# Inverse roots of two layer norms: a power on GpSimd in place of a bit trick and Newton steps

## What was changed

Every inverse root, (variance + 1e-5) to the power -0.5 for eight tiles at once, is worked out by GpSimd in two instructions: an addition and a power of two tensors. Before, VectorE made a first guess from the bits, and three Newton steps followed, on GpSimd for the first group of each norm and on VectorE for the second. The root of the first norm's second group comes after the sums of the first group's exponentials in GpSimd's order; that of the second norm's second group comes after the sixth scatter, with the two operations of the shift.

```diff
-        def refine(E, link, dst, v, y):
-
-            for step in range(3):
-                link(E.tensor_tensor(y, v, dst, ALU.mult))
-                if E is nc.vector:
-                    link(E.scalar_tensor_tensor(y, y, -0.5, dst, ALU.mult, ALU.mult))
-                    last = E.scalar_tensor_tensor(dst, y, 1.5, dst, ALU.add, ALU.mult)
...
+            link(G.memset(minus_half[:], -0.5))
...
-            tiles = slice(0, GT)
-            pool.wait_ge(guess1_done, 1)
-            refine(G, link, rstd1[:, tiles], ve[:, tiles], newton[:, tiles]).then_inc(norm1_known, 1)
-            pool.wait_ge(norm1_known, 1)
-
+            def inverse_root(dst, var):
+
+                link(G.tensor_scalar(ve[:, 0:GT], var, EPS, None, ALU.add))
+                return G.tensor_tensor(dst, ve[:, 0:GT], minus_half[:], ALU.pow)
+
+            def norm1(g):
+                tiles = slice(g * GT, (g + 1) * GT)
+                pool.wait_ge(var1_known, g + 1)
+                inverse_root(rstd1[:, tiles], mv1[:, tiles, 1]).then_inc(norm1_known[g], 1)
+                pool.wait_ge(norm1_known[g], 1)
+
+            def norm2(g):
+                tiles = slice(g * GT, (g + 1) * GT)
+                pool.wait_ge(var2_known, g + 1)
+                link(inverse_root(rstd2[:, tiles], mv2[:, tiles, 1]))
+                link(G.tensor_tensor(shift2[:, tiles], mv2[:, tiles, 0], rstd2[:, tiles], ALU.mult))
+                G.tensor_scalar(shift2[:, tiles], shift2[:, tiles], -1.0, None, ALU.mult).then_inc(norm2_known[g], 1)
+                pool.wait_ge(norm2_known[g], 1)
+
+            norm1(0)
             for g in range(GROUPS):
+                if g:
+                    norm1(g)
                 pool.wait_ge(exp_done, g + 1)
...
-            pool.wait_ge(guess2_done, 1)
-            link(refine(G, link, rstd2[:, tiles], ve[:, tiles], newton[:, tiles]))
...
+            norm2(0)
...
+                        if g == 0 and k == 0 and i == NORM2_AT:
+                            norm2(1)
...
-                if g == 0:
-                    dve.wait_ge(norm1_known, 1)
+                dve.wait_ge(norm1_known[g], 1)
...
             statistics1(0)
             statistics1(1)
-            norm1(0)
             statistics1(2)
             softmax(0)
             statistics1(3)
-            norm1(1)
             softmax(1)
             residual(0)
             statistics2(0)
-            norm2(0)
...
             statistics2(1)
-            norm2(1)
             choose(1)
```

More of the change, by code:

```diff
@@ L35 @@
 TAKEN = -3.0e38
-RSQRT_MAGIC = float(0x5F3759DF)
 ROW = 132
@@ L40 @@
 PEELED = 5
+NORM2_AT = 5
 BESIDE = (2, 2, 1, 1)
@@ L122, in build @@
         rstd2 = sb("rstd2", [P, TILES])
-        ve = sb("ve", [P, TILES])
-        newton = sb("newton", [P, TILES])
+        ve = sb("ve", [P, GT])
+        minus_half = sb("minus_half", [P, GT])
         x2 = sb("x2", [P, TILES, D])
@@ L228, in build @@
         ident_done = sem("ident_done")
-        guess1_done = sem("guess1_done")
-        norm1_known = sem("norm1_known")
-        guess2_done = sem("guess2_done")
+        var1_known = sem("var1_known")
+        norm1_known = [sem(f"norm1_known{g}") for g in range(GROUPS)]
+        var2_known = sem("var2_known")
         norm2_known = [sem(f"norm2_known{g}") for g in range(GROUPS)]
@@ L439, in _ @@
                 pool.wait_ge(sums_known, g + 1)
-            pool.wait_ge(guess2_done, 1)
-            link(refine(G, link, rstd2[:, tiles], ve[:, tiles], newton[:, tiles]))
-            link(G.tensor_tensor(shift2[:, tiles], mv2[:, tiles, 0], rstd2[:, tiles], ALU.mult))
-            G.tensor_scalar(shift2[:, tiles], shift2[:, tiles], -1.0, None, ALU.mult).then_inc(norm2_known[0], 1)
+            norm2(0)
             for g in range(GROUPS):
@@ L846, in _, with statistics @@
             V = nc.vector
[L849 to L859, removed]
+            def statistics(src, mv, tiles, known=None):
                 for i in tiles:
@@ L864, in statistics @@
                     last = V.bn_aggr(mv[:, i, :], stat[:, i, :])
-                link(last)
+                if known is not None:
+                    last.then_inc(known, 1)
+                else:
+                    link(last)
             def statistics1(q):
                 dve.wait_ge(ld_x[q], 16)
-                statistics(x_tile, mv1, range(q * QT, (q + 1) * QT))
-            def norm1(g):
-                tiles = slice(g * GT, (g + 1) * GT)
-                if g == 0:
-                    guess(rstd1[:, tiles], mv1[:, tiles, 1], ve[:, tiles]).then_inc(guess1_done, 1)
-                else:
-                    rsqrt(rstd1[:, tiles], mv1[:, tiles, 1], newton[:, tiles], ve[:, tiles])
+                statistics(x_tile, mv1, range(q * QT, (q + 1) * QT), (var1_known if q % QG == QG - 1 else None))
             def softmax(g):
@@ L904, in statistics2 @@
                 dve.wait_ge(x2_done, QG * (g + 1))
[L905 to L914, removed]
+                statistics(lambda i: x2[:, i, :], mv2, range(g * GT, (g + 1) * GT), var2_known)
             def wide(a):
@@ L988, in plan_blocks @@
                 link(V.tensor_scalar(count_i[:], counts, float(P - 1), None, ALU.add))
-                dve.wait_ge(norm2_known[0], 1)
-                gate_exponents(0)
-                gate_exponents(1)
+                for g in range(GROUPS):
+                    dve.wait_ge(norm2_known[g], 1)
+                    gate_exponents(g)
                 link(V.tensor_scalar(nblk_i[:], count_i[:], P.bit_length() - 1, None, ALU.logical_shift_right))
```

## The program it belongs to

```python
def _layernorm(x, axis=-1, eps=1e-05):
    m = jnp.mean(x, axis=axis, keepdims=True)
    v = jnp.var(x, axis=axis, keepdims=True)
    return (x - m) / jnp.sqrt(v + eps)
...
x = x + _L0_xattn_ref(_layernorm(x), ctx, ctx, w_q, w_k, w_v, 1)
x = x + _L0_ffn_ref(_layernorm(x), shared_w1, shared_w2, experts_w1, experts_w2, gate_w)
...
# attention: softmax(mask(q k^T / sqrt(128))) v
# ffn: shared = silu(x w1^T) w2^T
top_k_gates, top_k_idx = jax.lax.top_k(x_flat @ gate_w.T, 2)
top_k_gates = jax.nn.softmax(top_k_gates, axis=1)
# out = shared + sum over the two chosen experts of gate * silu(x w1_e^T) w2_e^T
```

## Baseline

| | us |
|---|---|
| median of 3 runs | 162.85 (162.51 to 167.22) |
| the profiled execution | 161.31 |
| its span, first to last instruction | 159.5 |
| TensorE matmul busy | 137.4 (86%) |
| VectorE busy | 88.7 (56%) |
| ScalarE busy | 60.5 (38%) |
| GpSimd busy | 90.2 (57%) |

### One profiled run, no edit

How to read it: one execution, slowest core, us unless ns; L and a number is a source line. 1 busy time by engine, 2 the same in 40 slices (tenths; PEclk the granted TensorE clock), 3 DMA queues, 4 the chain that set the end, 5 groups by cost and what they waited for, 6 DMA issues and landing times.

```text
span 159.5 us, 4179 instructions
## 1 busy us (share of the span) xinstructions
PE 137.4 (86%) x1121; PEld 123.2 (77%) x1122; DVE 88.7 (56%) x382; ACT 60.5 (38%) x109; POOL 90.2 (57%) x145
## 2 busy tenths in 40 slices
PE   6889649999999986979999999999999999998000
PEld 6458549976894955879999999999999999938000
DVE  6588895779568831544444554444444445247370
ACT  3237235778646930223332222223333222241320
POOL 5554547367777777774677764445555554440420
PEclk9999977999999999999999999999999999999955
DMA  5999993001113332333222222222122221182861
GB/s 181 336 380 292 390 425 146 0 21 56 63 51 88 107 102 87 85 89 85 51 51 85 79 79 58 68 70 67 53 67 66 67 67 48 36 236 86 251 234 35
DMA packets 16878, 19.29 MB, mean 121 GB/s; under 512 B 2515, under 2 KB 13910, under 8 KB 16608
## 3 DMA queue, kind: packets, MB, share of 16 engines
q1 hardware_dynamic: 14592, 14.87, 29.9%
q0 software_dynamic: 2272, 4.27, 8.1%
HBM read 12.80 MB, written 6.78 MB: 123 GB/s over the span
## 4 chain that ended last, share of the span: by engine, by line
PE 50%; POOL 14%; DMA 11%; DVE 10%; issue 6%; ACT 3%; SPq 1%; DVEq 0%; POOLq 0%
PE bank L707 20%; PE bank L695 20%; POOL routed L454 12%; DMA acts_sb<-acts 3%; DMA picked<-y_sb,goes_to 3%; DMA acts_sb<-picked 3%; PE bank L689 3%; DVE stat L861 2%; ACT sent L775 2%; DMA xg<-routed 1%; PE bank L593 1%; PE bank L493 1%; PE bank L520 1%; PE bank L556 1%; PE bank L542 1%
## 5 line engine op out<-in xcount | busy, mean ns | idle before, releaser
L828 ACT ACTIVATE hT<-bank 128x512 f32<-128x512 f32 x39 | 23.3, 597 | 56.9 <-PE bank L695 56.9
L707 PE MATMUL bank<-w_sb,hT 128*128 x312 | 41.4, 276 | 0.0
L695 PE MATMUL bank<-xgT,w_blk 128*128 128x128 f32 x312 | 41.2, 275 | 0.0
L454 POOL DMA_INDIRECT routed<-sent,place x32 | 31.9, 996 | 12.2 <-issue 8.5
L707 PEld LDWEIGHTS bank<-w_sb,hT 128*128 128x128 f32 x312 | 38.0, 192 | 0.2
L695 PEld LDWEIGHTS bank<-xgT,w_blk 128*128 128x128 f32 x312 | 38.0, 192 | 0.0
L473 POOL DMA_INDIRECT picked<-y_sb,goes_to x24 | 23.6, 982 | 21.2 <-DVE y_sb L1069 20.9
L1069 DVE COPY y_sb<-bank 128x128 f32<-128x128 f32 x24 | 7.0, 291 | 24.5 <-PE bank L707 24.5
L467 POOL DMA_INDIRECT picked<-y_early,goes_to x15 | 15.1, 1007 | 6.4 <-DVE y_early L1065 3.2
L639 PEld LDWEIGHTS bank<-w_sb,h_sb 128*128 128x128 f32 x128 | 14.7, 192 | 3.5 <-issue 2.0
L1058 DVE COPY w_blk<-w_sb 128x512 f32 x39 | 16.7, 428 | 0.1
(11 more groups left out here) (150 smaller groups left out, 156.4 us busy)
## 6 DMA issues: line engine op xcount, KB each, us to landing
w_sb<-w_cols SPq DMA_DIRECT2D x2, 2048.0 KB, 14.5
xg<-routed SPq DMA_DIRECT2D x39, 66.0 KB, 1.9
acts_sb<-acts SPq DMA_DIRECT2D x4, 512.0 KB, 5.8
acts_sb<-picked SPq DMA_DIRECT2D x8, 256.0 KB, 4.0
acts_sb<-acts SPq DMA_DIRECT2D x4, 256.0 KB, 6.3
routed<-empty_row SPq DMA_DIRECT2D x15, 66.0 KB, 2.7
out_rows<-acc SPq DMA_DIRECT2D x3, 256.0 KB, 2.6
w_sb<-w_cols SPq DMA_DIRECT2D x2, 256.0 KB, 7.4
```

Source lines behind the costliest of these rows:

```text
L454: G.indirect_dma_start(routed, bass.IndirectOffsetOnAxis(place[:, i, k:k + 1].bitcast(U32), 0), sent[:, i, k, :], None).then_inc(sent_high ...
L695: last = mm(ps_hT[u][:, c * P:(c + 1) * P], w1_blk[:, u, c * P:(c + 1) * P], xgT[:, u, :], start=True, stop=True)
L707: last = mm(ps_yb[u][:, 0:D], hT[:, u, c * P:(c + 1) * P], w2_sb[:, bass.ds(e, 1), c, :].rearrange("p a d -> p (a d)"), start=(c == 0), st ...
L828: A(hT[:, u, :], ps_hT[u][:], ACT.Silu).then_inc(hT_done, 1)
```

## Measured

The edit cost 3.0% of the run time.

The change made the kernel slower: 167.62 us in the median of four runs (167.37 to 170.21). Against the kernel before the ratio is 1.030, with a 95% interval of 1.026 to 1.034. Runs of both kernels scatter by several microseconds, the longer ones mostly at a lower mean granted clock of TensorE, and the ratios in this document leave out runs more than 1.5% above the fastest of their kernel, where the medians take in all. A fourth run of the kernel before took 166.28 us; with it its median would be 164.56 us. The profiled executions took 167.37 us after (span 165.6) and 161.31 us before (span 159.5), so this pair differs by 6.1 us where the ratio makes 4.9 us of 162.85.

A forecast was written before the change was run, and what follows sets the result against it. Two serial stretches were taken to bound the kernel: the second group's score scaling behind its root, and GpSimd's 32 scatters feeding TensorE. Net +0.1 us plus twice a 0.6 us power gave +1.3 us: 164.1 us, between 161.8 and 168.0.

The forecast's parts named there:

- the likeliest case: Whole kernel: a time within 2% of the kernel before, given a chance of 0.71.
- the power, 0.6 us: GpSimd's inverse root: one power estimated at 0.6 us from plain operations of 0.20 us and several passes more of arithmetic.
- 0.1 us plus twice the power: Both second roots together: net delay of +0.1 us plus twice the power, put at +1.3 us.
- 1.0 us less the power: Second group's score scaling: 18.9 us plus the power against 19.91 us, a gain of 1.0 us less the power.
- 1.1 us plus the power: Second norm's second root, moved into the row of scatters: three plain operations, the power and small gaps.
- A delay of the scatters moves the end one for one: GpSimd's scatters feeding TensorE's blocks: any delay reaches the end in full; an advance pays at most about 0.8 us.
- its scaling no longer waited: First group's score scaling: its 0.29 us wait for a root goes, since that root comes sooner.
- left the path: Second norm's first root: no longer on the critical path, as it has until after 31 us.
- The rival of a power of 3 us: Power done element by element on GpSimd, 3 us each: about 169 us; slower by over 2% had chance 0.24.

## Afterwards

### Why the prediction was wrong

The prediction was 164.1 us, within 2% of the kernel before; it took 167.62 us, 3.0% slower: 4.9 us more by the ratio, where 1.3 us more was forecast. The range (161.8 to 168.0) held it, the likeliest case didn't.

- **Main cause.** The power on GpSimd takes 1.67 us for 128 x 8 elements, where a plain operation of the same shape takes 0.20 us. Two of the four powers stand on the way to the scatters, GpSimd's 32 indirect stores that bring the rows to the experts: one between the first group's sums and the scaling of the second group's scores, one between the sixth and the seventh scatter. With a plain operation with constants in each power's place (which leaves out the root itself) and nothing else altered, the ratio to the kernel before fell from 1.030 (1.026 to 1.034) to 1.0045 (0.992 to 1.017). Twice 1.47 us is 2.9 us. Repeated beside each other on another chip, the ratio was 1.018 (1.006 to 1.029) against 1.034 (1.018 to 1.049); these intervals overlap, and about half of the loss stayed, so a part that comes from the order of the operations isn't excluded. The 1.47 us at each of the two places is read from the traces; how much of the whole time it explains is less sure.
- **The step that failed: the term "the power, 0.6 us".** The prediction had no row for it and took several plain operations' arithmetic for its size. The form of the sum, 0.1 us plus twice the power, held in its parts: VectorE's scaling of the second group's scores was forecast at 1.0 us less the power and came 0.61 us late in the kernel that changed only the first norm (1.67 less 1.0 is 0.67); the root among the scatters was forecast at 1.1 us plus the power and took 2.85 us. With 1.67 us in it the sum gives 3.4 us, 166.3 us.
- **The term that was missing: TensorE's clock.** "A delay of the scatters moves the end one for one" is too little. TensorE's wait for the rows of the fifth expert block grew from 0.83 to 4.69 us, and the granted clock behind it was 0.56 for 3.6 us, which is mostly half clock. From that block's first product to the last one of the 39 blocks it took 70.86 us instead of 69.55, 1.3 us more. The other executions on record agree: this stretch took 69.3 to 69.6 us in the four without low clock behind the wait (the kernel before, the first norm alone, and two with the wait filled with products of the identity) and 70.9 to 72.1 us in the seven with it. In whole runs it doesn't show: where the wait was filled with 18 products the clock stayed at 1.00, but the kernel took 171.75 us (ratio 1.062) against 170.42 us (1.042) for the change beside it. So what the low clock costs in the median isn't shown.
- **The first norm's half.** Its late root also lengthens TensorE's wait for the second group's exponentials from 3.45 to 4.35 us. Half clock follows that wait in the kernel before, too, for under 4 us (22.2 to 25.7 us). In three executions of the unaltered change TensorE then ran at half clock from under 4 to 12.4 us, and the first scatter came 13.6 to 17.9 us after the second scaling, against 12.97 us before. With the first norm alone changed the kernel took 165.22 us (ratio 1.014, 1.001 to 1.027), with the second alone 167.29 us (1.031, 1.019 to 1.043).
- **What held.** The first norm's first root was early and its scaling no longer waited (GpSimd had it at 11.4 us, VectorE wanted it at 13.2). The second norm's first root (30.2 us) left the path; ScalarE came to it at 32.9 us. VectorE lost 7.4 us of work, and no run shows a gain from that: it only waited longer for GpSimd (4.77 us at the second scaling), and with plain operations in the powers' places the kernel still wasn't faster than before.
- **The rival of a power of 3 us** had the place and the direction right and nearly twice the size: 169 us. Whether the power is worked out element by element no run shows.
- **Open:** why the low clock lasts under 4 us in one execution and 12 us in another of the same kernel, and how much of the 4.9 us it is on average. Measured delays give 3.5 us (0.61 and 2.85); the rest, 1.4 us, is of the size of what the low clock cost at the fifth block, 1.3 us, which is an argument and not a measurement. A part could also come from the loads of `x`: with both norms changed, VectorE's statistics of the second quad start at 7.85 to 8.30 us in eight executions, in the one of the kernel before at 7.02 us, and the cause isn't shown.

The Trainium skill, "TensorE: Matmul & The Clock Gate", Part 1, reports that the gate's factor was only ever measured at half or full, apart from a third value that needs three busy cores of a die. The rows agree for this kernel on one core: stretches show 0.50 or 1.00, and 0.56 is a window that holds both.

The Trainium skill, "GPSIMD Engine Reference", section 2.1 on instruction dispatch, has GpSimd's operation on two tensors as an ordinary loop in software. The rows don't show the loop itself; they show that the time of an operation on two tensors of 128 x 8 elements depends on the operation: 0.20 us for a product or a sum, 1.67 us for the power.

### What to carry to other kernels

Count what the replacement costs as one instruction on its engine before counting the instructions that it saves: twelve small operations on VectorE, beside GpSimd's sums, were cheaper than one power in GpSimd's queue, where every operation delays the scatters behind it. When a queue feeds TensorE, add to the delay what a longer wait does to its clock (here 1.3 us behind a wait of 4.69 us). To tell the price of an operation from that of its place, put a plain one in the same place.

### What the runs showed that was not expected

A float32 power of two tensors on GpSimd took 1.66 to 1.68 us in every instance, alone or among scatters. Stretches at half clock behind the same wait of TensorE, for the second group's exponentials, lasted from under 4 to 12.4 us in executions of one kernel, and even with that wait filled a stretch of 3.3 us at 0.51 followed 4 us later (28.0 to 31.3 us). A kernel with powers replaced by plain operations still had 3.8 us at 0.56 (72.0 to 75.8 us), soon after a wait of 2.76 us that was 0.83 before: in that execution TensorE came to the wait sooner (67.8 us against 69.4); why isn't shown.
